# A software pipeline of two attention layers on one core: the small steps and the transfers in another order

## The chip, the cores and the metric

The kernel runs on one core of a Trainium2 chip. The metric is the device time of one execution in microseconds (us), lower is better. The core has five engines that run their own instruction streams and meet at semaphores: TensorE (PE; its weight loads are PEld), VectorE (DVE), ScalarE (ACT), GpSimd (POOL), and SyncE (SP), which here issues every transfer.

## The reference, cut to what matters

The input is 32 sequences of 256 tokens with 128 channels. Two attention layers (16 heads of 8 channels, the first with a rotation of queries and keys) alternate with the same feed-forward product, each on a layernorm of its input and with a residual.

```python
x = x + attn_a(layernorm(x))      # rope on q, k; softmax(q k / sqrt(8)) v, then Wo + bo
x = x + ffn(layernorm(x))         # x W' + b, W' = W + up_aux (lora_up (lora_down down_aux))
x = x + attn_b(layernorm(x))      # weights times a scale each, no rope
x = x + ffn(layernorm(x))
```

## The kernel before, in words

One turn is one sequence through one attention layer and the feed-forward behind it, so there are 64 turns; turns 32 to 63 are the second layer and read what the first 32 stored in a DRAM tensor, mid. The turns are pipelined over phases (the Step c in the code). In phase c each engine does different stages of several turns; the offset in n.has(off) says which turn: the stage works on turn c + off. A phase is a loop over the 16 heads h, and on TensorE, VectorE and ScalarE the tables PE_AT, ACT_AT and DVE_AT say behind which head each small step stands. On GpSimd and SyncE POOL_ORDER and SP_ORDER give the order of a phase's jobs. All five are fixed program orders: an engine that waits holds up all that stands behind it.

The stages of a turn are, in order: statistics of the input (st1, var1, on VectorE), rstd1 on GpSimd, the normalised input xn, its transposition xnT, queries and keys (qk), the rotation on GpSimd (rope, first layer), the splits of each value in three bf16 pieces (tile part), a write of these to DRAM (parts) and the read of them back in the layout that TensorE wants (stacks: one transfer to qs, three to ks). Then TensorE multiplies each head's queries and keys twice: token by token, only to find each row's maximum on VectorE (ps_mx, two banks; mx), and one phase or two later key by key, with the maxima (mrow) as two more rows, for the exponentials on ScalarE (ps_st, three banks; pt). The products with the values (ps_pv, times_v) also give each row's sum. Job sums of SyncE moves these sums from o_sb to rs; VectorE takes the reciprocals (rinv); job reciprocals writes them to DRAM, waits for that to land, and reads them back spread over the partitions (rb); GpSimd multiplies (norm, ctxn). The output product y, the residual x1, its statistics, x1n, its transposition x1nT, the feed-forward z and the residual x2 follow, and a store every second phase. The small products share a tile of two banks, ps_small, by turns.

SyncE's job parts waits for the splits (parts_ok). Its job stacks begins so, and its four transfers land 16 each on stacks_in:

```python
reach_all(sp, n, (parts_out, 16, 4, 0), (st_ps, 16, 0, 0))
```

Its job sums waits for o_sb (o_ok), and job reciprocals for VectorE (rinv_ok) and, between its write and its two reads, for the write to land (rinv_out). On VectorE the reciprocal stands behind head 10:

```python
if h == DVE_AT["recip"] and n.has(-1):
    reach(dve, rsum_in, n, 32, 0)
```

## Time and profile before

| what | value |
| --- | --- |
| median of 3 runs | 1183.57 us (1182.38 to 1191.96) |
| the profiled execution | 1188.72 us |
| its span, first to last instruction | 1186.9 us |
| mean granted TensorE clock | 0.981 |
| TensorE busy | 1093.3 us, 92% |
| VectorE busy | 1018.6 us, 86% |
| ScalarE busy | 833.4 us, 70% |
| GpSimd busy | 640.3 us, 54% |
| transfers moved | 148.55 MB |

A busy time is the time in which an engine had an instruction under way; a share is of the span. Matmuls overlap one another, so the sum over a group of them can exceed the busy time. In a timeline a row is a run of like instructions in a row, with its start, its length and how many there are. A time to landing runs from the issue of a transfer to its completion semaphore.

### The profile page before, as it was taken

The numbers are of one execution on the slowest core, as the hardware profiler recorded it, in microseconds if no ns is written. First come the engines' busy times: TensorE is split into PE (matmuls) and PEld (weight loads), VectorE is DVE, ScalarE is ACT, GpSimd is POOL, SyncE is SP. The second block draws the span as 40 slices with busy tenths as digits, with TensorE's granted clock in tenths as the row PEclk, the third lists the DMA queues.
The fourth block names the chain that finished last, engine by engine and source line by source line (L and its number), as shares of the span: only waits on it lengthen the run. The fifth ranks groups of instructions, "written<-read, shape, count | busy, mean of one in ns | idle before, by whom it ended". The sixth has DMA issues, their size and how long they took to land.

```text
span 1186.9 us, 30549 instructions
## 1 busy us (share of the span) xinstructions
PE 1093.3 (92%) x9866; PEld 625.7 (53%) x9866; DVE 1018.6 (86%) x2248; ACT 833.4 (70%) x1729; POOL 640.3 (54%) x654
## 2 busy tenths in 40 slices
PE   2699999999999999999999999999999999999894
PEld 1255555555555555555555555555555555555453
DVE  2777898898999999989999999999999999998642
ACT  2266777777787777777777777777777777777571
POOL 6456767767776776776434533443453344344222
PEclk9998999999999999999999999999999999999886
DMA  3434444454454445444444444444454444444311
GB/s 115 123 100 121 137 133 127 134 138 120 129 146 132 128 130 142 124 131 138 139 131 137 139 126 126 133 139 128 129 140 122 128 135 136 129 131 136 96 37 39
DMA packets 141696, 148.55 MB, mean 125 GB/s; under 512 B 23474, under 2 KB 123954, under 8 KB 132274
## 3 DMA queue, kind: packets, MB, share of 16 engines
q1 hardware_dynamic: 141626, 147.65, 43.9%
q8 instruction: 40, 0.66, 0.2%
q14 instruction: 30, 0.25, 0.1%
HBM read 110.92 MB, written 34.60 MB: 123 GB/s over the span
## 4 chain that ended last, share of the span: by engine, by line
PE 47%; DVE 20%; DMA 13%; issue 8%; SPq 7%; POOL 2%; ACT 2%; DVEq 1%; ACTq 0%; POOLq 0%
PE ps_mx L655 12%; PE ps_st L644 11%; PE ps_pv L668 11%; DMA ks<-parts_dram 11%; DVE mx L543 10%; DVE x1n L563 6%; PE ps_small L700 4%; PE ps_small L715 3%; DVE xn L580 3%; SPq L329 2%; PE ps_small L729 1%; SPq L314 1%; PE ps_small L721 1%; SPq L325 1%; PE ps_small L686 1%
## 5 line engine op out<-in xcount | busy, mean ns | idle before, releaser
L543 DVE TENSOR_REDUCE mx<-ps_mx 128x2 f32<-128x512 f32 x1024 | 689.1, 684 | 113.9 <-PE ps_mx L655 104.0
L445 ACT ACTIVATE pt<-ps_st 128x512 f32<-128x512 f32 x1024 | 591.6, 598 | 268.8 <-PE ps_st L644 260.2
L655 PE MATMUL ps_mx<-ks,qs 72*128 72x256 bf16 x2048 | 405.3, 280 | 50.6 <-DMA ks<-parts_dram 27.8
L644 PE MATMUL ps_st<-qs,ks 74*128 74x256 bf16 x2048 | 399.8, 277 | 0.1
L668 PE MATMUL ps_pv<-pt,vpad 128*32 128x256 f32 x4096 | 330.4, 395 | 0.2
L644 PEld LDWEIGHTS ps_st<-qs,ks 74*128 74x128 bf16 x2048 | 158.4, 98 | 229.4 <-ACT pt L445 162.7
L655 PEld LDWEIGHTS ps_mx<-ks,qs 72*128 72x128 bf16 x2048 | 182.8, 99 | 135.8 <-DVE mx L543 75.3
L361 POOL TENSOR_TENSOR rstd<-ve,half_neg 128x2 f32<-128x2 f32 x64 | 44.9, 701 | 295.0 <-DVE ve L523 294.9
L668 PEld LDWEIGHTS ps_pv<-pt,vpad 128*32 128x32 f32 x4096 | 81.2, 108 | 109.2 <-issue 100.8
L563 DVE TENSOR_SCALAR x1n<-x,mv,rstd 128x128 f32<-128x128 f32 x128 | 122.2, 958 | 4.1 <-POOL rstd L361 4.1
L376 POOL TENSOR_TENSOR rstd<-ve,half_neg 128x2 f32<-128x2 f32 x64 | 44.3, 692 | 120.2 <-DVE ve L523 114.8
L369 POOL TENSOR_TENSOR part<-qk,part 128x512 bf16<-128x512 f32 x64 | 74.0, 1157 | 48.9 <-ACT part L430 46.3
L381 POOL TENSOR_TENSOR ctxn<-o_sb,rb 128x512 f32<-128x512 f32 x64 | 81.7, 1276 | 9.4 <-DMA rb<-rsum_dram 9.4
L580 DVE TENSOR_SCALAR xn<-xa,mv,rstd 128x128 f32<-128x128 f32 x128 | 74.5, 584 | 11.0 <-POOL rstd L376 11.0
L372 POOL TENSOR_TENSOR part<-rest,part 128x512 bf16<-128x512 f32 x64 | 74.0, 1157 | 5.0
L370 POOL TENSOR_TENSOR rest<-qk,part 128x512 f32<-128x512 f32 x64 | 74.0, 1157 | 0.0
L400 POOL TENSOR_TENSOR qk_cos<-qk_raw,pack_second 128x512 f32<-128x512 f32 x32 | 42.1, 1314 | 58.3 <-ACT qk_swap L435 58.3
L715 PE MATMUL ps_small<-pack_second,ctxn 128*128 128x128 f32 x512 | 69.3, 279 | 4.1 <-POOL ctxn L381 4.1
L715 PEld LDWEIGHTS ps_small<-pack_second,ctxn 128*128 128x128 f32 x512 | 63.6, 195 | 5.6 <-issue 3.7
L435 ACT ACTIVATE qk_swap<-ps_small,pack_first 64x256 f32<-64x256 f32 x128 | 53.1, 463 | 1.5
L394 POOL TENSOR_TENSOR x1b<-x,pack_rows 128x256 f32<-128x256 f32 x64 | 46.6, 728 | 0.0
L389 POOL TENSOR_TENSOR xb<-xr,pack_rows 128x256 f32<-128x256 f32 x64 | 46.5, 726 | 0.0
(58 smaller groups left out, 1002.5 us busy)
## 6 DMA issues: line engine op xcount, KB each, us to landing
qs<-parts_dram SPq DMA_DIRECT2D x64, 576.0 KB
ks<-parts_dram SPq DMA_DIRECT2D x192, 192.0 KB
parts_dram<-part SPq DMA_DIRECT2D x64, 384.0 KB, 4.8
rb<-rsum_dram SPq DMA_DIRECT2D x128, 128.0 KB
xa<-in_x SPq DMA_DIRECT2D x16, 256.0 KB, 2.8
xr<-in_x SPq DMA_DIRECT2D x16, 256.0 KB, 2.9
mid<-x SPq DMA_DIRECT2D x16, 256.0 KB, 2.3
xa<-mid SPq DMA_DIRECT2D x16, 256.0 KB, 3.0
```

The lines of the kernel that those rows point to most:

```text
L369: nc.gpsimd.tensor_tensor(part[:, :, 1], now, part[:, :, 0], ALU.subtract)
L370: nc.gpsimd.tensor_tensor(rest[:, :, :], now, part[:, :, 0], ALU.subtract).then_inc(rest_ok, 1)
L372: nc.gpsimd.tensor_tensor(part[:, :, 2], rest[:, :, :], part[:, :, 1], ALU.subtract).then_inc(parts_ok, 1)
L381: nc.gpsimd.tensor_tensor(ctxn[:, :, :], o_sb[:, n.ring(-2, 2)], rb[:, :, :], ALU.mult).then_inc(norm_ok, 1)
L445: nc.scalar.activation(pt[:, u, h % 4], ps_st[:, ST_BANK[h]], ACT.Exp, scale=float(D) ** -0.5).then_inc(exp_ok, 1)
L543: nc.vector.tensor_reduce(mx[:, n.ring(2, 2), :, h], ps_mx[:, h % 2], AX, ALU.max, negate=True).then_inc(mx_ok, 1)
L563: last = nc.vector.tensor_scalar(x1n[:, i], x1[:, i], mv2[:, i, 0:1], rstd2[:, i:i + 1], ALU.subtract, ALU.mult)
L580: last = nc.vector.tensor_scalar(xn[:, i], xa_now[:, i], mv1[:, i, 0:1], rstd1[:, i:i + 1], ALU.subtract, ALU.mult)
L644: last = mm(ps_st[:, ST_BANK[h], s], ks[0:KALL, r, h, s * 128:s * 128 + 128], qs[0:KALL, r, h, :], start=True, stop=True)
L655: last = mm(ps_mx[:, h % 2, i], qs[0:KMAX, r, h, i * 128:i * 128 + 128], ks[0:KMAX, r, h, :], start=True, stop=True)
L668: last = mm(ps_pv[32 * j:32 * j + 32, r], vpad[:, n.ring(off, 2), s, i, r * 4 + j, :], pt[:, u, j, s], start=(i == 0 and s == 0), stop=(i ...
L715: last = mm(bank[:, i * C:i * C + C], ctxn[:, r, i * 128:i * 128 + 128], woP[a][r], start=(r == 0), stop=(r == 1))
```

## The change

Five things change. Queries and keys move by a phase: xnT stands one turn earlier (offset 5 in place of 4), the splits and the write of the parts work on turn c + 4 in place of c + 3, and tile part gets a second buffer. The order tables are new. The feed-forward works on the residual x1 itself: the transposition takes x1 (x1T), the mean is taken out of the weights wfT once at the start, and the factor rstd2 is applied with the last addition, x2, now two instructions of 128x128. The normalisation xn moves from VectorE to ScalarE, as a scale and a bias (mr1, from GpSimd; nm1, from VectorE). The value products come in four groups of 16 matmul instructions in place of eight of 8, and the product for the maxima writes 128 columns in place of 32.

```diff
-PE_AT = {"z": 0, "xnT": 1, "mrow": 3, "q": 5, "k": 5, "x1nT": 9, "y0": 12, "y1": 12, "v": 13}
+PE_AT = {"x1T": 0, "q": 1, "k": 3, "mrow": 5, "z": 7, "v": 8, "y0": 11, "y1": 12, "xnT": 13}
...
-QUADS_AT = {(0, 0): 6, (0, 1): 7, (1, 0): 9, (1, 1): 10, (2, 0): 14, (2, 1): 17, (3, 0): 18, (3, 1): 19}
-POOL_ORDER = ["splits", "rstd2", "rstd1", "norm", "x1b", "xb", "rope"]
-SP_ORDER = ["parts", "rows", "sums", "stacks", "reciprocals"]
+QUADS_AT = {0: 6, 1: 10, 2: 14, 3: 18}
+POOL_ORDER = ["rstd2", "x1b", "norm", "xb", "rstd1", "rope", "splits"]
+SP_ORDER = ["stacks", "sums", "rows", "reciprocals", "parts"]
...
-        part = sb("part", [128, 2, PARTS, T], BF16)
+        part = sb("part", [128, 2, 2, PARTS, T], BF16)
...
-                if job == "parts" and n.has(3):
-                    reach_all(sp, n, (parts_ok, 1, 4, 0), (stacks_in, STACKS, 3, 0))
-                    sp.dma_start(parts_dram[n.ring(3, 2)].rearrange("w s p t -> p (w s) t"),
-                                 part[:, :, :, :].rearrange("p w s t -> p (w s) t")).then_inc(parts_out, 16)
+                if job == "parts" and n.has(4):
+                    reach_all(sp, n, (parts_ok, 1, 5, 0))
+                    sp.dma_start(parts_dram[n.ring(4, 2)].rearrange("w s p t -> p (w s) t"),
+                                 part[:, n.ring(4, 2)].rearrange("p w s t -> p (w s) t")).then_inc(parts_out, 16)
...
                     reach_all(sp, n,
                               (parts_out, 16, 4, 0),
+                              (stacks_in, STACKS, 3, 0),
                               (st_ps, 16, 0, 0))
...
-                if job == "splits" and n.has(3):
+                if job == "splits" and n.has(4):
...
                     nc.gpsimd.tensor_tensor(rstd1[:, :], ve1[:, :], half_neg[:, :], ALU.pow).then_inc(rstd1_ok, 1)
+                    reach(pool, rstd1_ok, n, 1, 6)
+                    nc.gpsimd.tensor_tensor(mr1[:, :], nm1[:, :], rstd1[:, :], ALU.mult).then_inc(mr1_ok, 1)
...
+                    for i in range(TT):
+                        if h == ACT_AT[f"xn_{i}"] and n.has(5):
+                            if i == 0:
+                                reach(act, mr1_ok, n, 1, 6)
+                                reach(act, xnT_ps, n, 1, 5)
+                            last = nc.scalar.activation(xn[:, i], xa[:, (n.c + 5) // 2 % 2, (n.c + 5) % 2, i],
+                                                        ACT.Identity, scale=rstd1[:, i:i + 1], bias=mr1[:, i:i + 1])
...
+                nc.vector.tensor_tensor(wfT, wfT, ps_pv[:, 1, 0:128], ALU.subtract).then_inc(setup_dve, 1)
...
+                if off == 5:
+                    reach(dve, xn_ok, n, 1, 5)
+                    nc.vector.tensor_scalar(nm1[:, :], mv[:, :, 0], -1.0, None, ALU.mult)
...
-                            last = nc.vector.tensor_scalar(x1n[:, i], x1[:, i], mv2[:, i, 0:1], rstd2[:, i:i + 1],
-                                                           ALU.subtract, ALU.mult)
...
-                            last = nc.vector.tensor_scalar(xn[:, i], xa_now[:, i], mv1[:, i, 0:1], rstd1[:, i:i + 1],
-                                                           ALU.subtract, ALU.mult)
...
-                        nc.vector.tensor_tensor(x2[:, (n.c - 4) // 2 % 2, n.c % 2], tiles(small(n, "z")),
-                                                x1b[:, :, :], ALU.add).then_inc(x2_ok, 1)
+                            last = nc.vector.scalar_tensor_tensor(
+                                x2[:, (n.c - 3) // 2 % 2, (n.c - 3) % 2, i], tiles(small(n, "z"))[:, i],
+                                rstd2[:, i:i + 1], x1b[:, i], ALU.mult, ALU.add)
...
-            def times_v(n, off, u, s):
+            def times_v(n, off, u):
...
+                for s in range(TT):
+                    for j in range(4):
+                        last = mm(ps_pv[32 * j:32 * j + 32, r], vpad[:, n.ring(off, 2), s, i, r * 4 + j, :],
+                                  pt[:, u, j, s], start=(i == 0 and s == 0), stop=(i == 1 and s == 1))
+                last.then_inc(pv_ps, 1)
```

On SyncE, one phase of the first layer as it stood, from the stacks to the next stacks (rs is the row sums, rsum_dram the write of the reciprocals, rb their read back):

```order
L325 DMA qs<-parts_dram 72x1x4096
L329 DMA ks<-parts_dram 24x1x4096 x3
L334 DMA rsum_dram<-rinv 128x32
L338 DMA rb<-rsum_dram 64x1x512 x2
L278 DMA parts_dram<-part 128x6x256
L296 DMA qs<-mrow 2x16x256
L271 DMA xr<-in_x 128x4x128
L314 DMA rs<-o_sb 64x1x32 x2
```

and the same stretch now:

```order
L329 DMA qs<-parts_dram 72x1x4096
L333 DMA ks<-parts_dram 24x1x4096 x3
L317 DMA rs<-o_sb 64x1x32 x2
L299 DMA qs<-mrow 2x16x256
L274 DMA xa<-in_x 128x4x128
L338 DMA rsum_dram<-rinv 128x32
L342 DMA rb<-rsum_dram 64x1x512 x2
L281 DMA parts_dram<-part 128x6x256
```

The row sums, the rows of maxima and the load moved from in front of the stacks to right behind them, and the parts to the end, directly in front of the next stacks.

On VectorE, the stretch that ends with the reciprocal and x1, as it stood:

```order
L563 TENSOR_SCALAR x1n<-x,mv,rstd 128x128
L543 TENSOR_REDUCE mx<-ps_mx 128x2
L563 TENSOR_SCALAR x1n<-x,mv,rstd 128x128
L543 TENSOR_REDUCE mx<-ps_mx 128x2
L580 TENSOR_SCALAR xn<-xa,mv,rstd 128x128
L543 TENSOR_REDUCE mx<-ps_mx 128x2
L580 TENSOR_SCALAR xn<-xa,mv,rstd 128x128
L543 TENSOR_REDUCE mx<-ps_mx 128x2 x2
L588 RECIPROCAL rinv<-rs 128x32
L543 TENSOR_REDUCE mx<-ps_mx 128x2 x2
L599 TENSOR_TENSOR x<-ps_small,xb 128x256
```

and now:

```order
L567 TENSOR_REDUCE mx<-ps_mx 128x2 x3
L621 SCALAR_TENSOR_TENSOR x<-ps_small,rstd,x1b 128x128
L567 TENSOR_REDUCE mx<-ps_mx 128x2
L621 SCALAR_TENSOR_TENSOR x<-ps_small,rstd,x1b 128x128
L567 TENSOR_REDUCE mx<-ps_mx 128x2 x2
L593 RECIPROCAL rinv<-rs 128x32
L567 TENSOR_REDUCE mx<-ps_mx 128x2 x2
L605 TENSOR_TENSOR x<-ps_small,xb 128x256
```

The four normalisations are gone, two halves of x2 stand among the maxima, and the reciprocal and x1 kept their places.

## Rows read from the trace of the kernel before

**Rows 1.** Windows: us, busy (instructions) by engine, granted clock, DMA share, GB/s.

```profile
600.00:700.00 100.00, 96.37 (x897) 54.84 (x894) 92.83 (x204) 74.66 (x153) 44.56 (x48) 1.00 0.49 137
```

**Rows 2.** TensorE's timeline at 606 us: start, length, instructions, and the idle time before.

```profile
606.72 0.39 PE L655 MATMUL ps_mx<-ks,qs 72*128 72x256 bf16 x2
606.95 0.38 PE L644 MATMUL ps_st<-qs,ks 74*128 74x256 bf16 x2
607.57 0.41 PE L707 MATMUL ps_small<-pack_first,x1n 128*128 128x128 f32 x2 [0.25 <-DVE x1n L563]
608.09 0.39 PE L655 MATMUL ps_mx<-ks,qs 72*128 72x256 bf16 x2
...
624.72 0.41 PE L707 MATMUL ps_small<-pack_first,x1n 128*128 128x128 f32 x2 [0.25 <-DVE x1n L563]
```

**Rows 3.** Groups by line and shape: busy us, mean ns, then idle time before.

```profile
L563 DVE TENSOR_SCALAR x1n<-x,mv,rstd 128x128 f32<-128x128 f32 x128 | 122.2, 958 | 4.1 <-POOL rstd L361 4.1
L580 DVE TENSOR_SCALAR xn<-xa,mv,rstd 128x128 f32<-128x128 f32 x128 | 74.5, 584 | 11.0 <-POOL rstd L376 11.0
L612 DVE TENSOR_TENSOR x<-ps_small,x1b 128x256 f32<-128x256 f32 x64 | 26.6, 416 | 6.7 <-PE ps_small L729 5.0 <-issue 1.7
L487 ACT ACTIVATE vpad<-ps_small,pack_rows 128x128 f32<-128x128 f32 x64 | 20.3, 378 | 0.0
```

**Rows 4.** SyncE's timeline from 605 us: the start and length of each issue.

```profile
605.52 0.81 SPq L325 DMA_DIRECT2D qs<-parts_dram  x1
...
611.40 0.33 SPq L334 DMA_DIRECT2D rsum_dram<-rinv  x1
615.25 1.16 SPq L338 DMA_DIRECT2D rb<-rsum_dram  x2
616.50 0.41 SPq L278 DMA_DIRECT2D parts_dram<-part  x1
...
622.28 0.80 SPq L325 DMA_DIRECT2D qs<-parts_dram  x1
...
632.42 1.16 SPq L338 DMA_DIRECT2D rb<-rsum_dram  x2
```

**Rows 5.** Line L334, the write of the reciprocals, over the whole run.

```profile
DMA to landing us min/median/max: 1.4/4.0/7.1
```

**Rows 6.** SyncE's timeline: the first stacks of the steady stretch, the last, and after.

```profile
87.15 0.80 SPq L325 DMA_DIRECT2D qs<-parts_dram  x1
...
1106.67 0.80 SPq L325 DMA_DIRECT2D qs<-parts_dram  x1
...
1110.22 0.33 SPq L334 DMA_DIRECT2D rsum_dram<-rinv  x1
1117.30 1.16 SPq L338 DMA_DIRECT2D rb<-rsum_dram  x2
...
1133.43 0.34 SPq L334 DMA_DIRECT2D rsum_dram<-rinv  x1
1134.89 1.13 SPq L338 DMA_DIRECT2D rb<-rsum_dram  x2
```

**Rows 7.** Line L278, the parts, from 560 to 800 us.

```profile
DMA to landing us min/median/max: 4.9/5.5/6.1
```

**Rows 8.** SyncE's waits: us in total, times, longest.

```profile
SPq L325 <- DMA parts_dram<-part: 8.4, 8, 2.4
```

**Rows 9.** TensorE's timeline in the last turns.

```profile
1159.97 0.64 PE L668 MATMUL ps_pv<-pt,vpad 128*32 128x256 f32 x8
...
1161.31 1.50 PE L668 MATMUL ps_pv<-pt,vpad 128*32 128x256 f32 x24
...
1181.18 0.66 PE L707 MATMUL ps_small<-pack_first,x1n 128*128 128x128 f32 x2 [2.83 <-DVE x1n L563]
```

**Rows 10.** The engines' waits: us in total, times, longest.

```profile
DVE rinv L588 <- DMA rs<-o_sb: 7.8, 3, 3.6
```

**Rows 11.** VectorE's timeline at 611 us.

```profile
611.04 0.34 DVE L588 RECIPROCAL rinv<-rs 128x32 f32<-128x32 f32 x1
```

More of the change, by code:

```diff
@@ L535, in step @@
                         reach(dve, stats1, n, 1, 6)
-                    if h == DVE_AT["var2"] and n.has(-3):
-                        reach(dve, stats2, n, 1, -2)
+                    if h == DVE_AT["var2"] and n.has(-2):
+                        reach(dve, stats2, n, 1, -1)
                     if n.has(2):
@@ L573, in step @@
                         variance(st1, mv1, ve1, n, 5, stats1, aggr1, ve1_ok)
-                    for i in range(TT):
-                        if h == DVE_AT[f"xn_{i}"] and n.has(5):
-                            if i == 0:
-                                reach(dve, rstd1_ok, n, 1, 6)
-                                reach(dve, xnT_ps, n, 1, 5)
-                            last = nc.vector.tensor_scalar(xn[:, i], xa_now[:, i], mv1[:, i, 0:1], rstd1[:, i:i + 1],
-                                                           ALU.subtract, ALU.mult)
-                            if i == 1:
-                                last.then_inc(xn_ok, 1)
                     if h == DVE_AT["recip"] and n.has(-1):
@@ L701, in small_product @@
                     done = qk_ps
-                if name == "x1nT":
+                if name == "x1T":
                     if 0 in pieces:
-                        reach(pe, x1n_ok, n, 1, -2)
+                        reach(pe, x1_ok, n, 1, -2)
                     for i in pieces:
-                        last = nc.tensor.transpose(bank[:, i * 128:i * 128 + 128], x1n[:, i], ident)
-                    done = x1nT_ps
+                        last = nc.tensor.transpose(bank[:, i * 128:i * 128 + 128], x1[:, i], ident)
+                    done = x1T_ps
                 if name == "y":
```

149 lines of the change are left out of this document (76 added, 73 removed).

## The prediction

> **What bounds the kernel now.** I read the windows first, then TensorE's order of time, then SyncE's, since these two tell different stories. In a steady stretch TensorE is busy 96.37 of 100 us at a granted clock of 1.00, VectorE 92.83, ScalarE 74.66, GpSimd 44.56 [rows 1]. A phase (one turn of 16 heads on every engine) lasts 624.72 - 607.57 = 17.15 us, read from one x1n transposition to the next [rows 2]. Within it TensorE starts the next pair of products 0.23 us after the last one where nothing holds it (606.72 to 606.95), but 0.62 us before the x1n transpositions and 0.52 us behind them [rows 2]: it waits for VectorE, which is busy with x1n (958 ns each) and xn (584 ns) [rows 3]. The two make 0.39 + 0.29 = 0.68 us a phase, about the only slack TensorE has. So by the engines alone the kernel is bound by TensorE, with VectorE close behind.
>
> The second reading is SyncE's. It issues every transfer of the kernel, in program order, into one queue, and blocks at each wait. In the phase at 605 us it issues the stacks (qs and ks) at 605.52, the reciprocals' write at 611.40, their read back (rb) at 615.25, the parts at 616.50 and the next stacks at 622.28 [rows 4]. The write of the reciprocals is 16 KB. It lands 1.4 us after its issue at the best, 4.0 in the median, 7.1 at the worst [rows 5]. Two places tell why: issued at 1133.43 with no stacks about, the read behind it starts 1.46 us later; issued at 1110.22 close behind the stacks of 1106.67, it starts 7.08 us later [rows 6]. **A small transfer put behind the stacks lands when the stacks do**, about 10 us after their first issue (605.52 to 615.25 is 9.73, 622.28 to 632.42 is 10.14, 1106.67 to 1117.30 is 10.63) [rows 4, 6]. This makes a closed chain through SyncE: stacks, reciprocals landed, rb, parts, parts landed, next stacks. Parts that follow rb directly land 4.9 to 6.1 us after their issue, median 5.5 [rows 7]. So the chain is 9.9 + 1.25 (615.25 to 616.50) + 5.5 = 16.65 us, against a phase of 17.15. It hides today with half a microsecond to spare: SyncE waited for landed parts 8 times in the whole run, 8.4 us in all [rows 8].
>
> **The change, part by part.** *VectorE* loses x1n and xn: 2 x 958 + 2 x 584 = 3.08 us a phase [rows 3]. It gains nm1, a 128x2 operation, and x2 in two halves with a scale in place of one addition of 416 ns; two halves cost between one such operation and two, so 0 to 0.42 us more, and I take 0.3 with 0.15 for nm1. Net 2.6 us less work. *ScalarE* gains two 128x128 activations, by the nearest row 378 ns each [rows 3], 0.76 us on an engine at 75%: hidden. GpSimd gains one 128x2 product, hidden too at 45% (in the first half of the turns it also holds the rotation; there its last steps, the splits, end about 14 us into the phase, and only SyncE's parts want them). *TensorE*: the value products in groups of 16. A lone group of 8 takes 0.64 us, three in a row 1.50 [rows 9], so each group that follows another directly costs 0.43 in place of 0.64: 0.2 us a pair, four pairs, 0.8 us a phase, bounded below by nothing. The row of maxima now fills all 128 columns, worth 0 to 0.1 us; I take 0.1. With the waits around x1n gone, TensorE by itself would come down to 17.15 - 0.68 - 0.8 - 0.1 = about 15.5 us. Once, at the start: a product, an addition and some fills, below 2 us.
>
> *SyncE's order* is the part that decides. It was parts, rows, sums, stacks, reciprocals; it becomes stacks, sums, rows, reciprocals, parts. Three things follow in the code. The sums (o_sb to rs) are now issued right behind the stacks, where before they went ahead of them. VectorE's reciprocal at head 10 waits for rs; today it practically never does, 7.8 us in 3 waits of the whole run [rows 10]. And the parts come last, behind the reciprocals, with the stacks as the very next thing, so that nothing is done while the parts fly; the double buffer of part and the earlier splits don't shorten that, as SyncE can't reach the parts' issue before rb's. The rows of maxima (mrow to qs) now also go behind the stacks; TensorE wants them at the next phase's first head, some 4 us after they would land, so they cost nothing unless the stacks start 4 us late. What is queued behind VectorE's wait: the maxima of heads 11 to 15, x1 and the statistics, and behind those TensorE's scores, which have only two banks for them.
>
> So the chain gains two links, rs and the write of the reciprocals in line:
> - stacks issued to rs landed: 9.9 (9.73 and 10.14; up to 10.63) [rows 4, 6];
> - the reciprocal and SyncE's issue behind it: 611.04 to 611.40, 0.36 [rows 4, 11];
> - the write issued to landed: 1.46 with an empty queue [rows 6]. Here a load of 256 KB, the maxima's rows and every second phase a store of 256 KB stand ahead of it, which partly drain while the reciprocal is taken. The trace has no such place; the nearest bounds are 1.46 and the median of all writes, 4.0, which are mostly behind stacks [rows 5]. I take 1.9, near the lower end, since this traffic is small beside stacks;
> - rb issued to parts issued: 1.25 [rows 4];
> - parts issued to landed: 5.5 (4.9 to 6.1) [rows 7].
>
> Sum 9.9 + 0.36 + 1.9 + 1.25 + 5.5 = **18.9 us a phase**. TensorE's 15.5 us then doesn't matter: the engines finish early and VectorE stands some 3.4 us a phase at the reciprocal. The chain closes from the stacks of 87.15, the fifth of 64, to the last of 1106.67, 59 intervals of 17.28 us [rows 6]. 59 x (18.9 - 17.28) = 95.6 us more. At the end, where no stacks are left, the chain of the last turns loses x1n, for which TensorE waits up to 2.83 us a time [rows 9]; I give it 5 us less. The profiled execution took 1188.72 us (span 1186.9): 1188.72 + 95.6 - 5 = 1279.3, and as the median of the runs lies 5.15 below it, **1274 us**. An error of 0.7 us in the sum of the links, which a mean over 59 phases allows, is 41 us: its own range is 1233 to 1315.
>
> **The rivals.**
> - *The small transfer overtakes.* If rs lands before VectorE reaches head 10 (10 of 16 heads into 15.5 us, 9.7; rs is issued behind ScalarE's o_sb at head 3, so within 6 us of its issue), the reciprocal isn't late and the chain is today's, 16.65 us, or a little less with nothing in front of the stacks, 16.4: 59 x (16.45 - 17.28) = -49, so 1183.57 - 49 - 5 = 1130 us, **faster**. Against it stands that the reciprocals' write doesn't overtake today: a median of 4.0 against 1.4. For it: rs goes between two places of the core's memory, and its path isn't that of the write. The Trainium skill speaks for it ("DMA: Bandwidth & Descriptors", Queues, rings and completion order): of data behind one another on one engine "a later one may finish its write before an earlier one", and completion isn't in the order of issue. By that rule alone the time would be this rival's 1130. Chance 0.09.
> - *The transfers are shorter once spread apart.* In the old order rs, loads and stores flew just ahead of the stacks. If stacks and parts each lose so much that the whole chain falls below 15.5, TensorE decides: 59 x (15.5 - 17.28) = -105, 1074 us. It would take 3.4 us out of 18.9, and the lowest of each link in the rows above (9.73, 0.36, 1.46, 1.25, 4.9) still sums to 17.7. Chance 0.05.
> - *A wash.* The links sum to 17.1 to 17.5, through parts that land early: 1172 to 1195 us. Chance 0.06.
> - *Worse.* The write behind loads and stores takes 3 us or more and the splits come late in the first half: 20 us a phase, 1183.57 + 59 x 2.72 - 5 = 1339 us. Chance 0.08.
>
> **How the numbers follow.** The forecast has 0.72. Slower by over 1% (about what a measurement of this kernel can tell from no change) are the forecast and the worse case, 0.80; within 1% the wash, 0.06; faster the first two rivals, 0.14. The range from 1170 to 1330 leaves out the faster cases, 0.14, and about 0.06 at the upper end.
>
> **What would show it.** In the profile of the changed kernel VectorE waits for rs before the reciprocal in nearly every phase, 150 to 230 us in all, in place of 7.8; the stacks start 18 to 20 us apart; SyncE waits for landed parts in every phase, about 5 us each time, in place of 8 times; TensorE's busy share falls to about 80% while its products in groups take about 1.08 us for 16; x1n is gone and VectorE's busy time is some 160 us less. It is wrong if rs lands within 6 us of its issue, or if the stacks start less than 17 us apart: then a link is mis-sized, and the windows would show TensorE over 95% busy again.

## The result, and the profile after

The changed kernel takes 1328.82 us (median of 4 runs, 1321.57 to 1330.94), the kernel before, run beside it, 1187.76 (4 runs, 1182.38 to 1204.03): a ratio of 1.119, 95% interval 1.111 to 1.128. That is slower, as forecast, by 141 us where the forecast had 90. It lies 1.2 us inside the range of 1170 to 1330, and two of its four executions lie outside it: that it fell inside was luck, since the first layer lost time that the forecast had no term for. The profiled execution took 1327.32 us (span 1325.5) at a mean granted clock of 0.894, against 0.981 before.

The page of the changed kernel, busy time by engine, and its windows for a stretch of each layer (us, busy time and instructions by engine, granted clock, DMA share, GB/s; before, [rows 1]):

```profile
PE 1152.5 (87%) x9868; PEld 715.6 (54%) x9868; DVE 862.1 (65%) x2121; ACT 855.3 (65%) x1857; POOL 652.9 (49%) x720
```

```profile
100.00:600.00 500.00, 448.39 (x3758) 281.84 (x3755) 327.06 (x801) 338.37 (x728) 305.47 (x315) 0.85 0.40 111
700.00:1200.00 500.00, 446.31 (x3992) 277.63 (x3985) 346.45 (x853) 328.50 (x725) 198.26 (x234) 0.92 0.44 120
```

VectorE has lost 156 us of work (1018.6 before) and TensorE executes nearly the same number of instructions, yet its busy time rose by 59 us: at a granted clock of 0.85 and 0.92 the same products last longer. No engine is full; the time is in a chain. SyncE's timeline shows it, in the second layer:

```profile
793.75 0.79 SPq L329 DMA_DIRECT2D qs<-parts_dram  x1
...
796.75 1.18 SPq L317 DMA_DIRECT2D rs<-o_sb  x2
...
804.72 0.34 SPq L338 DMA_DIRECT2D rsum_dram<-rinv  x1
806.19 1.15 SPq L342 DMA_DIRECT2D rb<-rsum_dram  x2
807.39 0.45 SPq L281 DMA_DIRECT2D parts_dram<-part  x1
812.84 0.79 SPq L329 DMA_DIRECT2D qs<-parts_dram  x1
```

Against [rows 4] each step now stands in line: 10.97 us from the stacks to the reciprocals' write, 1.47 to its read back, 1.20 to the parts, 5.45 until these have landed and the next stacks start, 19.09 in all. The profile's chain of the work that ended last, from 700 to 1200 us, runs mostly through the same steps; the landing of rs and of the parts is nearly half of it:

```profile
by line: DMA rs<-o_sb 27.7%; DMA parts_dram<-part 21.2%; SPq L333 7.7%; DMA rsum_dram<-rinv 5.7%; PE ps_pv L680 5.7%; PE ps_st L656 4.3%; SPq L342 4.2%; issue 4.2%; PE ps_mx L667 4.2%; SPq L329 3.1%; SPq L317 2.5%; PE ps_small L710 1.9%; DV
```

VectorE's timeline and TensorE's behind it show who stands for it:

```profile
804.34 0.35 DVE L593 RECIPROCAL rinv<-rs 128x32 f32<-128x32 f32 x1 [4.27 <-DMA rs<-o_sb]
```

```profile
805.29 0.53 PE L667 MATMUL ps_mx<-ks,qs 72*128 72x256 bf16 x2 [2.91 <-DVE mx L567]
...
806.60 1.94 PE L680 MATMUL ps_pv<-pt,vpad 128*32 128x256 f32 x16
808.47 0.55 PE L656 MATMUL ps_st<-qs,ks 74*128 74x256 bf16 x2
```

The row sums were issued at 796.75 and VectorE got them at 804.34, 10.6 us after the stacks. Its maxima stop, TensorE stops 2.91 us behind it, and comes back slower: a group of 16 value products takes 1.94 us here, 1.07 elsewhere. The waits of both kinds over the whole run (us in total, times, longest), which were 7.8 in 3 [rows 10] and 8.4 in 8 [rows 8]:

```profile
DVE rinv L593 <- DMA rs<-o_sb: 76.7, 29, 5.4
```

```profile
SPq L329 <- DMA parts_dram<-part: 220.1, 64, 5.3
```

SyncE waits for landed parts in every phase, as forecast, though 3.4 us each time where the forecast had 5. VectorE waits for rs practically only in the second layer (28 of the 29 times; once before, 0.8 us). How far the phases are apart shows where the rest of the time is; these are the stacks of SyncE's timeline, number 5, 29, 35, 62 and 64 of the 64:

```profile
85.47 0.80 SPq L329 DMA_DIRECT2D qs<-parts_dram  x1
...
577.70 0.81 SPq L329 DMA_DIRECT2D qs<-parts_dram  x1
...
698.26 0.80 SPq L329 DMA_DIRECT2D qs<-parts_dram  x1
...
1214.80 0.79 SPq L329 DMA_DIRECT2D qs<-parts_dram  x1
...
1252.08 0.81 SPq L329 DMA_DIRECT2D qs<-parts_dram  x1
```

In the first layer the phase is (577.70 - 85.47) / 24 = 20.51 us, in the second (1214.80 - 698.26) / 27 = 19.13, over all 59 intervals 19.77, against 17.28 before [rows 6]. SyncE's timeline divides the phase too. From the stacks to the reciprocals' write, to the read, to the parts and to the next stacks it is 12.53, 1.51, 1.90 and 4.57 us in the mean of the first layer's 24, and 10.79, 1.52, 1.26 and 5.56 in the second's 27. So the first link is what is longer in the first layer: VectorE doesn't wait for rs there, it comes late to the reciprocal. In the first layer, from 300 to 500 us, none of the computing engines' listed waits is for a transfer, and no transfer stands in the chain that ended last. What happens instead is in ScalarE's timeline and in TensorE's, one phase:

```profile
394.84 0.95 ACT L445 ACTIVATE qk_swap<-ps_small,pack_first 64x256 f32<-64x256 f32 x2
395.80 0.60 ACT L455 ACTIVATE pt<-ps_st 128x512 f32<-128x512 f32 x1
396.30 0.59 ACT L471 ACTIVATE o_sb<-ps_pv 128x512 f32<-128x512 f32 x1
396.77 0.60 ACT L455 ACTIVATE pt<-ps_st 128x512 f32<-128x512 f32 x1
397.25 0.49 ACT L443 ACTIVATE qk_raw<-ps_small,pack_first 128x256 f32<-128x256 f32 x1
397.75 0.47 ACT L445 ACTIVATE qk_swap<-ps_small,pack_first 64x256 f32<-64x256 f32 x1
```

```profile
396.45 0.39 PE L656 MATMUL ps_st<-qs,ks 74*128 74x256 bf16 x2 [0.86 <-ACT pt L455]
...
399.63 1.22 PE L739 MATMUL ps_small<-pack_first,x1T 128*128 128x128 f32 x4 [1.21 <-ACT qk_swap L445]
400.65 0.63 PE L667 MATMUL ps_mx<-ks,qs 72*128 72x256 bf16 x2
```

and in windows of the same phase, 2 us each:

```profile
394.00:396.00 2.00, 1.20 (x11) 0.60 (x8) 1.77 (x6) 1.95 (x5) 0.37 (x1) 1.00 0.63 193
...
398.00:400.00 2.00, 0.80 (x7) 0.48 (x4) 0.00 (x0) 1.94 (x5) 0.34 (x1) 0.81 0.52 147
400.00:402.00 2.00, 2.00 (x11) 1.75 (x11) 0.68 (x2) 0.87 (x3) 2.00 (x2) 0.50 0.52 142
...
408.00:410.00 2.00, 2.00 (x13) 1.77 (x12) 0.81 (x2) 0.71 (x2) 0.29 (x1) 0.63 0.44 135
```

ScalarE is full (1.94 of 2 us) with the six copies of queries and keys, o_sb and mrow among its exponentials at heads 1 to 5. TensorE waits for its exponentials and then for the bank that the copies hold. Its clock falls to 0.50, the 1.2 GHz level, for about ten microseconds, and a pair of products takes 0.63 us in place of 0.38. In the chain that ended last this phase passes to ScalarE with the first copy and back to TensorE with z, 5.78 us later; it is 5.8 us in most of the first layer's phases:

```profile
393.85 0.04 ACT qk_raw L443
...
399.63 1.22 PE ps_small L739 x4
```

Windows from one such first copy to the next show what the clock adds:

```profile
353.94:372.28 18.34, 15.63 (x155) 9.97 (x154) 13.33 (x34) 13.72 (x30) 12.13 (x13) 1.00 0.40 114
372.28:393.85 21.57, 20.17 (x156) 12.27 (x155) 13.36 (x33) 14.15 (x30) 12.61 (x14) 0.76 0.41 112
393.85:416.54 22.69, 20.22 (x156) 13.03 (x155) 13.35 (x33) 14.17 (x31) 12.61 (x14) 0.77 0.39 108
```

The work is the same. Where the clock stays at 1.00 a phase takes 18.34 us, less than the 19.13 of SyncE's chain in the second layer; where it falls, 3.2 and 4.4 us more.

### The profile page after: what moved, and what is told of

It reads as the page before. It is cut to its first block, busy times and chain, and to the rows that moved or that the text cites. A ratio compares the mean times of both kernels' runs of the same rounds, so it can differ in the third digit from the quotient of the medians.

```text
span 1325.5 us, 30805 instructions
## 1 busy us (share of the span) xinstructions
PE 1152.5 (87%) x9868; PEld 715.6 (54%) x9868; DVE 862.1 (65%) x2121; ACT 855.3 (65%) x1857; POOL 652.9 (49%) x720
## 4 chain that ended last, share of the span: by engine, by line
PE 39%; DMA 27%; ACT 10%; SPq 9%; issue 8%; DVE 4%; POOL 3%; ACTq 0%; DVEq 0%; POOLq 0%
DMA rs<-o_sb 13%; PE ps_pv L680 11%; DMA parts_dram<-part 10%; PE ps_st L656 9%; PE ps_mx L667 9%; SPq L333 4%; ACT qk_swap L445 3%; ACT pt L455 3%; DVE mx L567 3%; DMA rsum_dram<-rinv 3%; PE ps_small L710 3%; PE ps_small L725 2%; PE ps_small L739 2%; SPq L342 2%; SPq L329 2%
## 5 line engine op out<-in xcount | busy, mean ns | idle before, releaser
L667 PE MATMUL ps_mx<-ks,qs 72*128 72x256 bf16 x2048 | 431.7, 296 | 62.0 <-DVE mx L567 46.4
L656 PE MATMUL ps_st<-qs,ks 74*128 74x256 bf16 x2048 | 426.4, 293 | 59.7 <-ACT pt L455 57.9
L656 PEld LDWEIGHTS ps_st<-qs,ks 74*128 74x128 bf16 x2048 | 175.7, 102 | 249.2 <-ACT pt L455 118.9
L680 PEld LDWEIGHTS ps_pv<-pt,vpad 128*32 128x32 f32 x4096 | 119.5, 118 | 116.4 <-issue 66.5
L440 ACT ACTIVATE qk<-ps_small,pack_first,pack_rows 128x256 f32<-128x256 f32 x64 | 37.4, 584 | 89.6 <-PE ps_small L710 89.6
L725 PE MATMUL ps_small<-pack_second,ctxn 128*128 128x128 f32 x512 | 85.4, 294 | 7.0 <-POOL ctxn L391 7.0
L443 ACT ACTIVATE qk_raw<-ps_small,pack_first 128x256 f32<-128x256 f32 x64 | 30.7, 480 | 91.8 <-PE ps_small L710 91.7
L593 DVE RECIPROCAL rinv<-rs 128x32 f32<-128x32 f32 x64 | 22.3, 348 | 76.9 <-DMA rs<-o_sb 76.7
L739 PE MATMUL ps_small<-pack_first,x1T 128*128 128x128 f32 x256 | 55.1, 348 | 19.3 <-ACT qk_swap L445 17.1
L491 ACT ACTIVATE xn<-xa,mr,rstd 128x128 f32<-128x128 f32 x128 | 61.5, 484 | 0.7 <-POOL mr L386 0.7
```

The source lines that it names most:

```text
L491: last = nc.scalar.activation(xn[:, i], xa[:, (n.c + 5) // 2 % 2, (n.c + 5) % 2, i], ACT.Identity, scale=rstd1[:, i:i + 1], bias=mr1[:, i: ...
L656: last = mm(ps_st[:, ST_BANK[h], s], ks[0:KALL, r, h, s * 128:s * 128 + 128], qs[0:KALL, r, h, :], start=True, stop=True)
L667: last = mm(ps_mx[:, h % 2, i], qs[0:KMAX, r, h, i * 128:i * 128 + 128], ks[0:KMAX, r, h, :], start=True, stop=True)
L680: last = mm(ps_pv[32 * j:32 * j + 32, r], vpad[:, n.ring(off, 2), s, i, r * 4 + j, :], pt[:, u, j, s], start=(i == 0 and s == 0), stop=(i ...
L725: last = mm(bank[:, i * C:i * C + C], ctxn[:, r, i * 128:i * 128 + 128], woP[a][r], start=(r == 0), stop=(r == 1))
L739: last = mm(bank[:, i * C:i * C + C], x1T[:, i * 128:i * 128 + 128], wfT, start=True, stop=True)
```

## The experiments

Two theories stood after the result. **Theory 1** (the second layer, and the forecast's): the closed chain through SyncE, stacks, rs, reciprocal, write, read, parts, stacks, sets the phase. **Theory 2** (the first layer): ScalarE's copies, re-placed into heads 1 to 5 by the new tables, hold up TensorE. A rival of both says that the slower clock or the transfers themselves are the cause, whatever the order. Each run stood beside runs of the kernel before, to which its ratio refers; their medians went from 1187 to 1199 us, so between runs of different groups the ratio and the phase are the fairer measure.

### The sums back in front of the stacks

```diff
-SP_ORDER = ["stacks", "sums", "rows", "reciprocals", "parts"]
+SP_ORDER = ["sums", "stacks", "rows", "reciprocals", "parts"]
```

> The changed kernel with one thing altered: SyncE issues the row sums (rs) ahead of the stacks again (order sums, stacks, rows, reciprocals, parts). Theory 1, the chain through SyncE (rs behind the stacks, parts last): the wait for rs is gone, the chain loses rs and the reciprocal and is 9.9 + 1.25 + 5.5 us plus the issue of rs, 17 to 18 us, so the second layer's stacks come every 17 to 18 us in place of 19.1, and the time falls by 30 to 60 us. Theory 2, ScalarE's crowded heads 1 to 5 and TensorE's fallen clock: the spacing stays within 0.5 us of 20.6 in the first layer and 19.1 in the second, and the time within 15 us of 1328. Both could hold, each in one layer: then only the second layer moves.

Measured: 1328.48 us, ratio 1.108 (1.103 to 1.114): the changed kernel's time again. The phases are 20.46 and 19.28 us, so theory 1's 17 to 18 for the second layer failed, and the numbers are theory 2's. The link that was taken out is gone all the same (VectorE waits for rs once, 1.7 us), and others stand in its place. The rows of maxima, behind the stacks, now come late for TensorE, and GpSimd waits for rb; from the waits of this kernel:

```profile
POOL ctxn L391 <- DMA rb<-rsum_dram: 265.6, 63, 6.7
PE ps_st L656 <- DMA qs<-mrow: 59.9, 42, 2.5
```

and from TensorE's timeline:

```profile
822.03 0.39 PE L656 MATMUL ps_st<-qs,ks 74*128 74x256 bf16 x2 [2.14 <-DMA qs<-mrow]
```

So the rows, which I had costed at nothing behind the stacks, close a chain of nearly the same length: stacks (issued at 811.90 in this phase), rows landed (822.03), the next phase's first head, o_sb at head 3 (829.49), rs, stacks (831.54), 19.64 us in all. From 700 to 1200 us the rows' landing is 33.7% of the chain that ended last.

### The kernel before, with the sums behind the stacks

```diff
-SP_ORDER = ["parts", "rows", "sums", "stacks", "reciprocals"]
+SP_ORDER = ["parts", "rows", "stacks", "sums", "reciprocals"]
```

> The kernel before with one thing altered: SyncE issues the row sums behind the stacks (order parts, rows, stacks, sums, reciprocals). Theory 1: VectorE stands at the reciprocal in every phase, and the chain of 18.9 us less what parts and rows overlap (up to 1 us) holds in both layers: 18 to 19 us a phase, 1230 to 1290 us. Theory 2: nothing of ScalarE's work has moved, so 1183 to 1200 us.

Measured: 1455.92 us, ratio 1.215 (1.203 to 1.227). The direction was right and the size far off: 21.75 us a phase in the mean, where I expected 18 to 19. VectorE waits for rs in all phases (187.1 us in 63 waits), and SyncE for the reciprocal 372.5 us in 64. The chain here is longer than I had it. In one of the shorter phases SyncE's timeline has the stacks at 610.26 and the next at 630.12, 19.86 us later; the reciprocal, held until 620.21, stands in front of the rest of the phase's heads on VectorE, so the next mrow and o_sb come late (627.61 and 627.99), and the rows, for which the stacks queue, later still.

### The changed kernel without the rotation

The first layer takes the second layer's way: four ScalarE copies in place of six and no work of GpSimd for the rotation, which is left out of the computation.

```diff
+    def plain(self, off):
+        return True
...
-                    for (w, lot), at in QK_OUT_AT[n.second(4)].items():
+                    for (w, lot), at in QK_OUT_AT[n.plain(4)].items():
```

> The changed kernel, with the rotation of queries and keys in the first layer left out: both layers take the second layer's way (four copies by ScalarE in place of six, none of GpSimd's four rotation steps), so its output isn't the reference's; all other work is there. Theory 2: the first layer loses ScalarE's crowd and the fallen clock and runs like the second, 19.1 us a phase in place of 20.6, some 40 us less, 1280 to 1295 us. Theory 1 by itself, with the same SyncE order in both layers: under 10 us less. In both, the second layer stays at 19.1 us.

Measured: 1273.59 us, ratio 1.063 (1.057 to 1.068), clock 0.928. The first layer's phase falls to 19.14 us (24 intervals) beside 18.92 in the second (27), and VectorE now waits for rs in both, 132.2 us in 51 waits. Against the first experiment, run on the same chip, what the rotation brings costs 55 us. With it gone all 59 intervals are 19.00 us in the mean, where the forecast's chain had 18.9. That the time too equals the forecast's 1274 is chance, since the kernel before took 1199.06 us beside it.

### The parts before the reciprocals

```diff
-SP_ORDER = ["stacks", "sums", "rows", "reciprocals", "parts"]
+SP_ORDER = ["stacks", "sums", "rows", "parts", "reciprocals"]
```

> The changed kernel with one thing altered: SyncE issues the parts ahead of the reciprocals (order stacks, sums, rows, parts, reciprocals). Theory 1, SyncE's chain: the parts no longer fly alone behind rb, 5.5 us leave the chain, though rb now stands ahead of the stacks; the second layer goes from 19.1 to 15.5 to 17.5 us a phase. The rows of maxima are still behind the stacks, which the run with the sums first showed to hold up TensorE's first head, so the upper half is likelier. In the first layer the parts wait for the splits and hold up the reciprocals: 19 to 21. 1240 to 1300 us. Theory 2, ScalarE's crowd and the clock: within 15 us of 1328.

Measured: 1281.32 us, ratio 1.075 (1.065 to 1.085). The second layer's phase falls from 19.13 to 17.09 us: the parts no longer stand behind the write and read of the reciprocals, which took 2.67 us between them. That is theory 1's chain, cut open. The first layer gains nothing (21.02 us): there the parts wait for GpSimd's splits, 325.5 us in 64 waits over the run, and hold up the reciprocals behind them.

### Sums and rows in front of the stacks

```diff
-SP_ORDER = ["stacks", "sums", "rows", "reciprocals", "parts"]
+SP_ORDER = ["sums", "rows", "stacks", "reciprocals", "parts"]
```

> The changed kernel with one thing altered: SyncE issues the sums, then the rows of maxima, then the stacks, the reciprocals and the parts, so neither small transfer is behind the stacks; only the reciprocals' write is, as in the kernel before. Theory 1: the chain is 9.9 + 1.25 + 5.5 = 16.65 us and the second layer's stacks come every 16.6 to 17.5 us, 45 to 70 us less in that layer alone; the first layer loses its share too unless ScalarE's crowd holds it at 19 to 20.6. 1180 to 1285 us. Theory 2 alone: 1315 to 1340 us.

Measured: 1469.19 us, ratio 1.233 (1.219 to 1.247); my expectation of 1180 to 1285 failed by nearly 200 us. I had counted two phases between the stacks and their first use, and the code leaves one: the maxima at the next phase's head 0 are the first to read them. SyncE's timeline and TensorE's, in the second layer:

```profile
799.16 0.70 SPq L299 DMA_DIRECT2D qs<-mrow  x1
...
800.44 0.81 SPq L329 DMA_DIRECT2D qs<-parts_dram  x1
```

```profile
810.14 0.39 PE L667 MATMUL ps_mx<-ks,qs 72*128 72x256 bf16 x2 [2.63 <-DMA ks<-parts_dram]
```

The stacks go out at 800.44, when mrow and o_sb have been copied, and land 9.7 us later; TensorE's next phase begins then. The stacks' landing is on every chain, and each job put ahead of them delays it.

### The same, with the read of the reciprocals cut in four

```diff
...
-                    for i in range(2):
-                        sp.dma_start(rb[i:128:2], back[i].unsqueeze(1).broadcast_to((4, 16, 512))
+                    for j in range(4):
+                        sp.dma_start(rb[32 * j:32 * j + 32], back[:, j].unsqueeze(0).broadcast_to((16, 2, 512))
```

> As the run with the rows first, and rb is read by four transfers of 32 rows, whose slowest dimension is 16 and not 4, in place of two of 64. If the parts' 5.5 us are the time behind an rb that runs on a few of the transfer engines, the parts now land in about 3 us, the chain is 9.9 + 2.3 + 3 = 15.2 us and the second layer runs at the engines' own 15.5 to 16.5 us a phase; if rb's length has another cause, it is slower than the run with the rows first by the 1.1 us a phase of two more issues. First layer as there. 1150 to 1260 us.

Measured: 1459.66 us, ratio 1.225 (1.212 to 1.237), an interval that overlaps the last one's. TensorE still waits for the stacks (145.7 us in 49 waits, 148.0 in 50 before). The shape of the small read isn't what holds the phase; that the four issues take 2.5 us in place of 1.2 is part of this result.

### The same again, with ScalarE's copies spread

```diff
-PE_AT = {"x1T": 0, "q": 1, "k": 3, "mrow": 5, "z": 7, "v": 8, "y0": 11, "y1": 12, "xnT": 13}
+PE_AT = {"x1T": 0, "q": 1, "k": 3, "mrow": 5, "z": 10, "v": 11, "y0": 13, "y1": 13, "xnT": 14}
...
-QK_OUT_AT = [{(0, 0): 1, (0, 1): 2, (0, 2): 2, (1, 0): 4, (1, 1): 4, (1, 2): 5},
+QK_OUT_AT = [{(0, 0): 1, (0, 1): 2, (0, 2): 4, (1, 0): 6, (1, 1): 7, (1, 2): 8},
```

> As the run with four rb transfers, and the copies of queries and keys are spread over ScalarE's heads 1 to 8 in place of 1 to 5, with the feed-forward product at head 10, the values at 11, the output product at 13 and VectorE's steps behind them. If ScalarE's crowd at heads 1 to 5 is what starves TensorE in the first layer (and lets its granted clock fall), the first layer now runs within 1 us of the second, 16 to 17.5 us a phase at a clock over 0.97, and the time is 1080 to 1160 us; if not, the first layer stays where the run with four rb transfers has it.

Measured: 1417.0 us, ratio 1.189 (1.170 to 1.208): 43 us less. In the first layer (100 to 500 us) the granted clock goes from 0.81 to 0.91; the waits for the stacks remain, 99.8 us in 43. The first layer's phase falls from 22.11 to 20.75 us and the second's from 22.12 to 21.69, far from the 16 to 17.5 expected. Theory 2 is borne out in direction only, and the tables moved other steps too (the reciprocal to head 8, the small products to later heads).

### The small transfers on ScalarE's queue

The changed kernel, with rs, the rows of maxima and the write of the reciprocals issued by ScalarE, into its own queue.

```diff
...
+                        for i in range(2):
+                            nc.scalar.dma_start(rs[64 * i:64 * i + 64, :], o_sb[16 + i:128:32, n.ring(-1, 2)]
+                                                ).then_inc(rsum_in, 16)
+                    if h == 12 and n.has(-1):
+                        reach(act, rinv_ok, n, 1, 0)
+                        reach(act, rb_in, n, 32, -1)
+                        nc.scalar.dma_start(rsum_dram, rinv[:, :]).then_inc(rinv_out, 16)
```

> The changed kernel, with the three small transfers (rs, the rows of maxima, the write of the reciprocals) issued by ScalarE on its own queue in place of SyncE's; SyncE's order is otherwise the changed one (stacks first, parts last). Theory 1, small transfers held up behind the stacks in one queue: rs lands about 2 us after its issue, VectorE no longer waits for it, the parts no longer wait for the stacks' landing, and the second layer runs at the engines' own 15.5 to 17 us a phase in place of 19.1 (ScalarE pays about 2 us a phase for the issues). The first layer keeps ScalarE's crowd: 18.5 to 21. 1190 to 1270 us. If rs is as late on the other queue (the transfer engines, not the queue, are what is busy), the time stays within 20 us of 1328.

Measured: 1449.03 us, ratio 1.215 (1.202 to 1.229), outside both expectations. The question was whether rs lands sooner on a queue of its own. It doesn't; from SyncE's, ScalarE's and VectorE's timelines:

```profile
812.72 0.80 SPq L318 DMA_DIRECT2D qs<-parts_dram  x1
```

```profile
823.40 0.35 DVE L593 RECIPROCAL rinv<-rs 128x32 f32<-128x32 f32 x1 [1.15 <-DMA rs<-o_sb]
```

```profile
824.66 0.32 ACTq L471 DMA_DIRECT2D rsum_dram<-rinv  x1
```

ScalarE issued rs at 813.66 and VectorE had it at 823.40, 10.68 us after the stacks. In the 25 phases with stacks in which VectorE waits for it, it is there 8.7 to 11.6 us after them (median 10.6); in the changed kernel, on one queue, 9.7 to 11.4 in 28 (10.2). In the last turn, with no stacks about, it is there 2.3 us after its own issue. So the small transfer lands with the stacks on either queue: what holds it up is the stacks in flight and not its place behind them in a queue. The reciprocals' write lands in 1.4 us in the median, but that shows nothing of queues: here it goes out 11.94 us behind the stacks, when these have most likely landed (9.7 us where a run above shows it). The one write issued while they flew, 6.06 us behind the last stacks, took 4.9 us.

And ScalarE now holds issues and waits among its exponentials, which VectorE and TensorE want. Its timeline:

```profile
813.66 1.14 ACTq L466 DMA_DIRECT2D rs<-o_sb  x2
814.90 0.60 ACT L442 ACTIVATE pt<-ps_st 128x512 f32<-128x512 f32 x1 [1.27 <-PE ps_pv L680]
```

The issue of rs takes 1.14 us and the next exponential comes 1.27 us late; TensorE's waits for exponentials rise from 57.9 to 112.8 us, the clock to 0.77 at 100 to 500 us. The write goes out at head 12, and the stacks, at 812.72 and 833.04, are 20.3 us apart. The time of ScalarE bought nothing here.

### The two together

The tables of the spread kernel on the kernel just shown, with the write of the reciprocals at ScalarE's head 10 in place of 12.

> As the run with the small transfers on ScalarE's queue, with ScalarE's copies of queries and keys spread over heads 1 to 8 and the small products moved behind them. Theory 2 for the first layer (ScalarE's crowd at heads 1 to 5 starves TensorE, and its granted clock falls then): the first layer comes within 1 us of the second, 16 to 17.5 us a phase, clock over 0.97, 1110 to 1190 us. Without theory 2, the first layer stays where it is in that run.

Measured: 1512.26 us, ratio 1.268 (1.255 to 1.282), the slowest of all: with the spread copies the splits end later and SyncE waits for them in front of the parts (232.7 us in 32 waits), and TensorE waits 200.4 us for exponentials. The two repairs hurt each other; why by so much I didn't separate.

### The kernel before, with the groups of 16 alone

```diff
-QUADS_AT = {(0, 0): 6, (0, 1): 7, (1, 0): 9, (1, 1): 10, (2, 0): 14, (2, 1): 17, (3, 0): 18, (3, 1): 19}
+QUADS_AT = {0: 6, 1: 10, 2: 14, 3: 18}
```

> The kernel before with one part of the change: the value products in four groups of 16. TensorE's work falls by 0.8 us a phase (0.2 us for each of four pairs); but the chain through SyncE, 16.65 us, then stands, so at most 0.5 us of 17.15 is won: 0 to 35 us faster. If the groups of 16 let ScalarE's exponentials or VectorE's maxima run dry (TensorE gives them nothing for 1.08 us), it is up to 15 us slower than before.

Measured: 1176.65 us (1174.16 to 1183.95), ratio 0.986 (0.978 to 0.994) to 1189.18 beside it: a little faster than both kernels. TensorE's busy time falls from 1093.3 to 1046.8 us, 46 us, which is 0.73 a phase where I had put 0.8; the time falls by 12.5. In the profiled executions (1183.95 and 1188.72 us) the stacks are 17.27 us apart, where the kernel before had 17.28: the phase did not get shorter at all. What was saved went into TensorE's waits for VectorE's maxima, and a third as much into those for the stacks; the kernel before, then this one:

```profile
PE ps_mx L655 <- DVE mx L543: 12.1, 46, 0.6
PE ps_mx L655 <- DMA ks<-parts_dram: 27.8, 17, 14.4
```

```profile
PE ps_mx L655 <- DVE mx L543: 48.3, 79, 0.8
PE ps_mx L655 <- DMA ks<-parts_dram: 39.4, 25, 14.9
```

### The same, with the rows and o_sb a head earlier

```diff
-PE_AT = {"z": 0, "xnT": 1, "mrow": 3, "q": 5, "k": 5, "x1nT": 9, "y0": 12, "y1": 12, "v": 13}
-ACT_AT = {"xnT": 3, "o_sb": 3, "mrow": 3, "x1nT": 9, "v": 13}
+PE_AT = {"z": 0, "xnT": 1, "mrow": 2, "q": 5, "k": 5, "x1nT": 9, "y0": 12, "y1": 12, "v": 13}
+ACT_AT = {"xnT": 2, "o_sb": 2, "mrow": 2, "x1nT": 9, "v": 13}
...
-QUADS_AT = {0: 6, 1: 10, 2: 14, 3: 18}
+QUADS_AT = {0: 6, 1: 10, 2: 14, 3: 17}
```

> The kernel before with value products in groups of 16, and the maxima's product, its copy mrow and o_sb one head earlier (head 2 in place of 3), the last value group with them. If the engines in the groups-only kernel wait for the stacks' landing (67 us over the run, 1176.65 us) and the stacks go out as soon as mrow and o_sb are there, one head earlier, about 1 us, takes most of that wait away: 1110 to 1165 us, with TensorE's waits for ks under 30 us. Rival: the copies at head 2 come in front of exponentials that TensorE needs and the last value group waits for the exponentials of head 15; the time only changes its place: 1170 to 1200 us.

Measured: 1204.08 us, ratio 1.015 (1.011 to 1.019): the rival, 4 us above its range. TensorE's waits for the stacks did fall, to 19.6 us, and the second layer's phase from 17.42 to 17.05. The first layer's rose from 17.25 to 18.14. TensorE's product for the maxima now comes before x2 has emptied its bank, and SyncE waits longer for GpSimd's splits (104.1 us against 73.6):

```profile
PE ps_small L692 <- DVE x L612: 22.1, 23, 1.4
```

In the groups-only kernel this wait was 9.6 us.

### The changed kernel with its copies one to a head

```diff
-PE_AT = {"x1T": 0, "q": 1, "k": 3, "mrow": 5, "z": 7, "v": 8, "y0": 11, "y1": 12, "xnT": 13}
+PE_AT = {"x1T": 0, "q": 1, "k": 3, "mrow": 5, "z": 8, "v": 9, "y0": 11, "y1": 12, "xnT": 13}
...
-QK_OUT_AT = [{(0, 0): 1, (0, 1): 2, (0, 2): 2, (1, 0): 4, (1, 1): 4, (1, 2): 5},
+QK_OUT_AT = [{(0, 0): 1, (0, 1): 2, (0, 2): 3, (1, 0): 4, (1, 1): 6, (1, 2): 7},
```

> The changed kernel with the rotation kept and its six ScalarE copies of queries and keys one to a head (1, 2, 3, 4, 6, 7 in place of 1, 2, 2, 4, 4, 5); z, v and x2 one head later to make room. If the first layer's 20.6 us a phase against 19.1 in the second come from ScalarE's crowd at heads 1 to 5 (late o_sb, late row sums, TensorE starved and its clock down), the first layer comes down to about 19 to 19.6: some 25 to 27 phases by 1.0 to 1.6 us, so 25 to 43 us less, 1285 to 1305 us, with a granted clock over 0.90. Rival: the first layer's phase is set by GpSimd's rotation and splits, which start when the last copy is out; copies two heads later make the parts later, and the time stays or rises: 1320 to 1380 us.

Measured: 1313.88 us, ratio 1.109 (1.104 to 1.113): 15 us less than the changed kernel, between the two expectations. The clock at 100 to 500 us rises from 0.85 to 0.91 (at 700 to 1200 it stays at 0.92), and the first layer's phase falls only from 20.51 to 20.25. The second layer's, whose copies stand where they stood, falls by nearly as much, from 19.13 to 18.92. TensorE's timeline shows what took back the gain, and SyncE's the parts and the next stacks of the same phase:

```profile
398.46 0.71 PE L739 MATMUL ps_small<-pack_first,x1T 128*128 128x128 f32 x4 [1.91 <-ACT qk_swap L445]
```

```profile
407.17 0.37 SPq L281 DMA_DIRECT2D parts_dram<-part  x1
409.93 0.81 SPq L329 DMA_DIRECT2D qs<-parts_dram  x1
```

The last copy, at head 7, frees the bank that z wants at head 8, so TensorE's wait for it moved along and grew from 1.21 to 1.91 us. In the chain that ended last ScalarE's part, from the first copy at 391.60 to z at 398.46, is now 6.86 us, where it was 5.78: what the higher clock gave back, the later copies took. The rival's late splits do occur, but cost nothing. The parts go out 3.55 us behind rb (2.85 in the mean of the first layer, 1.90 in the changed kernel), with nothing left in their way, and land 2.76 us later; from rb to the next stacks that is 6.31 us, where the second layer of the changed kernel has 6.82. So the crowd had its part in the clock's fall, and ScalarE's copies and the bank that they hold, not GpSimd's splits, stand in the first layer's chain in both kernels (in one phase of this one, at 233 us, the chain passes through the rotation).

The rival of both theories, the clock or the transfers whatever the order, falls in this form: an order alone took 2.04 us out of the second layer's phase, and the rotation left out took the first layer's to the second's. The clock has its part only behind the stalls.

## Why the prediction was right, and where it was short

**The chain through SyncE: right, link by link, in the second layer.** Forecast 18.9 us a phase, measured 19.13. Stacks to the write: 10.26 forecast (9.9 and 0.36), 10.97 in the phase shown. Write to read: I chose 1.9 between 1.46 and 4.0, and it was 1.47, the lower end: its landing is 1.5 in the median over the run, 3.3 at the worst, so the load, the rows and the store ahead of the write held it up little. Read to parts 1.25, measured 1.20; parts landed 5.5, measured 5.45. The experiment that puts the parts before the reciprocals takes 2.04 us out of the phase, so the chain isn't only a list of times that fit: it is what bounds. (It was one chain of several: the sums put back in front gained nothing, as the rows closed the next.) My reason for the first link, a place behind the stacks in one queue, wasn't needed: rs was as late on a queue of its own.

**"ScalarE gains two 128x128 activations ... hidden" and "the engines finish early": the step that failed, in the first layer.** The sum of ScalarE's work was right (855.3 us against 833.4 before, less than 0.4 us a phase more). What I left uncosted was the new places of work that it had already: six copies at heads 1 to 5 in the first layer, where the tables before had them at heads 5 to 9, away from mrow and o_sb at head 3. An engine with a share of 65% is full for these five heads. So VectorE does not stand 3.4 us at the reciprocal there; it comes late, and the first link is 12.53 us where I had 10.26. The whole gap follows from the stacks' rows: 59 intervals of 18.9 would be 1115 us, and 1166.6 were measured, 51.5 more; the 24 of the first layer are 24 x 1.61 = 39 of these, the six between the two measured stretches 7, the second layer's 27 x 0.23 = 6. That it comes from what the rotation brings is shown (19.14 without it). The chain that ended last divides it: ScalarE's copies hold it for 5.78 us of a phase, and where the clock then falls TensorE's products add 3.2 and 4.4 us to 18.34 in the phases shown. GpSimd's late splits add nothing. What the phase would be with the copies elsewhere and the clock kept, no run shows: the one that spread the copies raised the clock, lengthened ScalarE's part to 6.86 us and won 0.26.

**TensorE's busy share and VectorE's waits.** I had TensorE at about 80%: it is 87%, since the clock stretched its products, which no term of mine had. VectorE's waits for rs were forecast at 150 to 230 us, and are 76.7: they occur almost only in the second layer, because in the first VectorE is late itself.

**The groups of 16** take 1.07 us as forecast, and alone they save 0.73 us a phase of TensorE's time (0.8 forecast). **The tail**: from the last stacks to the end it was 1186.9 - 1106.67 = 80.2 us and is 1325.5 - 1252.08 = 73.4, so 6.8 less against 5.

**What I had wrong of the kernel before.** I held TensorE to be its bound, with SyncE's chain half a microsecond below. The groups-only kernel shows others at the same height, since 46 us of TensorE's work left the phase as long as it was. One is VectorE's maxima, for which TensorE then waits 36 us more. The other runs through mrow and o_sb at head 3, the issues of rows and rs, then the stacks, which land just as the next phase's first maxima want them (12 us more); with the rows a head earlier the second layer's phase fell by 0.36 us. A wait of SyncE's helper line in the kernel before would have shown it; I had read only the waits that stood at the transfers' own lines:

```profile
SPq L88 <- ACT mrow L456: 121.3, 61, 6.5
```

I also read the slack wrongly. Of the 0.68 us that I had TensorE wait around an x1n transposition, 0.41 are the transposition itself and 0.25 are idle [rows 2]. Nothing in the forecast hangs on it, but the 15.5 us of two rivals does. (The wash, by the sum used for the other rivals, would be 1168 to 1192 us, not 1172 to 1195.)

**The rivals.** "The small transfer overtakes" fell: rs, issued 3.00 us behind the stacks, was there for VectorE 10.6 us after them. The sentence of the Trainium skill that I had speak for it ("DMA: Bandwidth & Descriptors", Queues, rings and completion order) lets a later transfer's data finish before an earlier one's, but it goes on: the increment of the semaphore lands only after every earlier write from that engine, across its queues. VectorE waits for the semaphore, so read to its end the sentence speaks against this rival, and the runs agree with it. Of different queues the same section of the Trainium skill says that an engine takes turns between them packet by packet. No run here shows rs gain by that: on ScalarE's queue it was there 10.68 us after the stacks. The "worse" case, 20 us a phase and 1339 us, is nearer to what was measured (19.77 and 1328.82) than the forecast is, but by luck: the write behind loads took 1.5 us and not 3, and the splits, late by 0.64 us in the first layer's mean, were made up by parts that landed 0.99 us sooner than in the second's.

## What to carry to other kernels

Draw the closed chain through a queue for every order of its jobs, and for each transfer behind a large one count its landing as the large one's, on whichever queue it is; then look which chain is next, because here other orders of the five jobs closed other ones. A table that moves work an engine already has must be costed by the heads where it lands, not by the engine's share. And a stall can cost twice where the clock falls after it (18.34 us a phase without the fall, up to 22.69 with it): price the stalls that are left, not only the sum of the work.

## What the runs showed that I had not expected

TensorE's clock goes down to 0.50 for about 10 us in the phase shown, within a program that is 87% busy; TensorE had been busy for 1.20, 1.55 and 0.80 of 2 us each from 394 to 400 us. Windows of 2 us over the run show 33 such falls between 100 and 1200 us, and one in the kernel before between 100 and 1100. At the two levels pairs of products take 0.38 and 0.63 us, value groups 1.07 and 1.94. In the second layer the clock also fell behind the reciprocal's wait, after 2.91 us of idle time (0.50 from 806 to 808 us).

What is in flight matters more than the queue. The same 16 KB write landed in 1.5 us in the median in the changed kernel, issued when the stacks had landed, and in 4.0 in the kernel before, issued while they flew; rs, where VectorE waited for it, came 7.1 us after its issue in the median on the stacks' queue, 9.0 on the other, and 2.3 with no stacks about. The larger loads did not profit from the second queue: they took 7.5 us in the median, against 4.9 in the changed kernel and 2.9 before. Whether the data of rs came late or only its completion, no run here shows.
